# First group's first layer in two halves of 16 rows, stored lookup by lookup, with k1 split in four

## The diff under test

Group 0 is cut in two halves of 16 rows. Its lookups are in another order (first five for half 0, then five for half 1); half 0 is stored lookup by lookup from two queues, SyncE's and ScalarE's, and three of its seven windows are issued by ScalarE. The first layer of each half goes in four rounds of two pieces (the last of one). Half 1 is stored by 12 DMAs, and its first layer stands between the slots of group 0. The first-layer work of group 1 stands behind later slots of group 0 than before (P_SLOTS 24 to 39, not 8 to 27); from group 1 on the slots are as they were. `k1` is loaded and split in four column parts. The fill of `blocks` goes from GpSimd to VectorE, and group 2's first two lookups go from ahead of group 0 into it.

```diff
-XA_SLOT = 0
-X0T_SLOT = 27
-PAIR_SLOTS = [1, 3, 9, 13, 17, 19, 21]
-HI_SLOTS = [2, 6, 10, 16, 18, 20, 22]
-LO_SLOTS = [3, 7, 11, 17, 19, 21, 23]
-P_SLOTS = [8, 13, 18, 22, 23, 26, 27]
-X1_SLOT_SCA, X1_SLOT_VEC, Z0_SLOT_VEC = 30, 33, 37
+XA_SLOT = (18, 0)
+X0T_SLOT = (33, 27)
+PAIR_SLOTS = ([19, 21, 23, 27, 29, 31, 33], [1, 3, 9, 13, 17, 19, 21])
+HI_SLOTS = ([20, 22, 25, 28, 30, 32, 35], [2, 6, 10, 16, 18, 20, 22])
+LO_SLOTS = ([21, 23, 27, 29, 31, 33, 37], [3, 7, 11, 17, 19, 21, 23])
+P_SLOTS = ([24, 26, 30, 32, 34, 36, 39], [8, 13, 18, 22, 23, 26, 27])
+X1_SLOT_SCA, X1_SLOT_VEC, Z0_SLOT_VEC = (38, 30), (39, 33), (39, 37)
...
+HALF_XA, HALF_PAIRS, HALF_HI, HALF_LO, HALF_P = 2, [3, 7, 9, 11], [4, 8, 10, 12], [7, 9, 11, 13], [11, 13, 15, 17]
+HALF_X0T, HALF_X1_SCA, HALF_X1_VEC, HALF_Z0 = 13, 16, 17, 19
+HB = GB // 2
+HN = HB * D
+ROUNDS = [range(c, min(c + 2, NP)) for c in range(0, NP, 2)]
+NR = len(ROUNDS)
+HM = LM // 2
+FIRST_STORES = 4 * HM, 3 * LP
+KQ = 4
+FIRST_BY_SP = 4
+FIRST_LOOKUPS = [3, 3, 4]
...
+        def store_first(engine, k, s):
+            engine.wait_ge(first_gathered[k], 16)
+            for first, parts in ((0, LP), (M, LP // 2)):
+                m = first + HM * s + k
+                engine.dma_start(x0_rows[m:m + LM * (parts - 1) + 1:LM, 0:HB, :],
+                                 rows[64 * s:64 * s + HB * parts, 0, k]).then_inc(first_stored[0], 16)
...
+        def load_first_xq(engine, h, q):
+            for fields, at in ((32, 0), (M - 32, 1)):
+                r = x0_rows[32 * at:32 * at + fields, h * HB:(h + 1) * HB, :].rearrange("m b d -> m (b d)").rearrange(
+                    "m (j q i) -> q m j i", q=4, i=32)
+                engine.dma_start(xq[32 * q:32 * q + fields, at, 2 * h:2 * h + 2], r[q]).then_inc(first_xq_loaded[h], 16)
...
+        def load_first_windows(engine, h, c):
+            r = x0_rows[RC * c:RC * c + M, h * HB:(h + 1) * HB, :].rearrange("m b d -> m (b d)")
+            windows = bass.AP(r.tensor, r.offset, [r.ap[0], [r.ap[0][0], RC], r.ap[1]],
+                              runtime_checks=r.runtime_checks)
+            engine.dma_start(pair_hi[:, c, half(h)].bitcast(f32), windows).then_inc(first_rot_loaded[h][c // 2], 16)
...
-                if g > 0:
-                    sp.wait_ge(first_made, g * NP)
-                sp.wait_ge(rows_stored[g % 2], dmas(g, STORES))
+                if g == 1:
+                    sp.wait_ge(xa_kept, 2)
+                else:
+                    sp.wait_ge(first_made, pieces(g))
+                sp.wait_ge(rows_stored[g % 2], dmas_but_first(g, STORES))
                 at = slice(g * GB, (g + 1) * GB)
                 row = x0_rows[0:M, at, :].rearrange("m b d -> m (b d)")
                 sp.dma_start(xa[:, :], row.unsqueeze(1).to_broadcast([M, RC, GN])).then_inc(xa_loaded, 16)
...
                 for c in range(NP):
+                    if g == 1:
+                        sp.wait_ge(half_made, NR + c // 2 + 1)
...
+            def store_second():
+                for k in range(HM, LM):
+                    sp.wait_ge(first_gathered[k], 16)
+                for first, parts in ((0, LP), (M, LP // 2)):
+                    for p in range(parts):
+                        for s in range(2):
+                            m = first + p * LM + s * HM
+                            n = 64 * s + p * HB
+                            sp.dma_start(x0_rows[m:m + HM, HB:GB, :].rearrange("m b d -> b m d"),
+                                         rows[n:n + HB, 0, HM:LM]).then_inc(first_stored[1], 16)
...
+            def load_first_xa(h):
+                sp.wait_ge(first_stored[h], FIRST_STORES[h] * 16)
+                row = x0_rows[0:M, h * HB:(h + 1) * HB, :].rearrange("m b d -> m (b d)")
+                sp.dma_start(xa[:, half(h)], row.unsqueeze(1).to_broadcast([M, RC, HN])
+                             ).then_inc(first_xa_loaded[h], 16)
...
+            for h in range(2):
+                load_first_ids(h)
             sp.dma_start(w0_raw, k0_pairs.rearrange("p c o -> p (c o)")).then_inc(w0_loaded, 16)
             sp.dma_start(w0_swapped, k0_swapped.rearrange("p c o -> p (c o)")).then_inc(w0_loaded, 16)
-            sp.dma_start(k1_raw, k1_t).then_inc(k1_loaded, 16)
-            sp.dma_start(mask[:, :], block_mask).then_inc(small_loaded, 16)
+            for q in range(KQ):
+                sp.dma_start(k1_raw[:, k1_cols(q)], k1_t[:, k1_cols(q)]).then_inc(k1_loaded[q], 16)
+            for k in range(HM):
+                store_first(sp, k, 0)
+            load_first_xa(0)
+            for c in range(FIRST_BY_SP):
+                load_first_windows(sp, 0, c)
             sp.wait_ge(zeroed, 3)
-            store_rows(0)
-            load_x0(0)
-            load_xq(0)
+            for q in range(4):
+                load_first_xq(sp, 0, q)
+            store_second()
+            load_first_xa(1)
+            for c in range(NP):
+                load_first_windows(sp, 1, c)
+            for q in range(4):
+                load_first_xq(sp, 1, q)
             load_ids(2)
             store_rows(1)
             load_x0(1)
...
+            def first_gathers(h):
+                at = slice(h * HM, (h + 1) * HM)
+                pool.wait_ge(first_ids_loaded[h], 2 * 16)
+                nc.gpsimd.tensor_tensor(idx[:, 0, at], ids_sb[:, 0, at], first_starts[:, :], ALU.add
+                                        ).then_inc(first_idx_ready, 1)
+                pool.wait_ge(first_idx_ready, h + 1)
+                for k in range(h * HM, (h + 1) * HM):
+                    nc.gpsimd.indirect_dma_start(
+                        rows[:, 0, k], None, tables,
+                        bass.IndirectOffsetOnAxis(ap=idx[:, 0, k:k + 1], axis=0)).then_inc(first_gathered[k], 16)
...
+            pool.wait_ge(first_starts_loaded, 2 * 16)
+            for h in range(2):
+                first_gathers(h)
             pool.wait_ge(starts_loaded, 16)
-            for g in range(2):
-                set_idx(g)
-            for g in range(2):
-                wait_idx(g)
-                for k in range(LM):
-                    gather(g, k)
-            nc.gpsimd.memset(blocks[:, :, :, :, :].rearrange("n e j b m -> n (e j b m)"), 0.0
-                             ).then_inc(blocks_zeroed, 1)
-            pool.wait_ge(small_loaded, 16)
-            pool.wait_ge(blocks_zeroed, 1)
-            for e in range(2):
-                nc.gpsimd.tensor_copy(blocks[:, e, :, :, M:M1],
-                                      mask[:, :].unsqueeze(1).unsqueeze(3).to_broadcast([128, NT, TB, 1])
-                                      ).then_inc(blocks_set, 1)
+            set_idx(1)
+            wait_idx(1)
+            for k in range(LM):
+                gather(1, k)
             set_idx(2)
             wait_idx(2)
-            for k in range(LOOKUPS[0]):
-                gather(2, k)
             for g in range(NG):
...
+            def first_layer_half(h, i):
+                n = h * NR + i + 1
+                if h == 1 and i == 0:
+                    pe.wait_ge(z0_ready, 1)
+                pe.wait_ge(half_hi_ready, n)
+                ps = x1_ps[:, half(h)]
+                for c in ROUNDS[i]:
+                    nc.tensor.matmul(ps, w0_hi[:, c, :], pair_hi[:, c, half(h)], start=c == 0, stop=False)
+                    nc.tensor.matmul(ps, w0_lo[:, c, :], pair_hi[:, c, half(h)], start=False, stop=False)
+                pe.wait_ge(half_lo_ready, n)
+                for c in ROUNDS[i]:
+                    ins = nc.tensor.matmul(ps, w0_hi[:, c, :], half_low(i)[:, c - ROUNDS[i].start], start=False,
+                                           stop=c == NP - 1)
+                ins.then_inc(half_made, 1)
...
+                if g == 0 and s == NY // 2:
+                    pe.wait_ge(x1_hi_ready, 2)
+                    pe.wait_ge(x1_lo_ready, 2)
+                if g == 0 and s < NC:
+                    q = ((c + 1) * MC * O - 1) // (M * O // KQ)
+                    pe.wait_ge(k1_hi_ready, q + 1)
+                    pe.wait_ge(k1_lo_ready, q + 1)
...
+                    if g == 0 and s in HALF_P:
+                        first_layer_half(1, HALF_P.index(s))
+                    if g + 1 < NG and s in P_SLOTS[g > 0]:
+                        first_layer(g + 1, P_SLOTS[g > 0].index(s))
...
+            for s in range(2):
+                act.dma_start(first_starts[on_partitions(s), :], fields_of_halves(table_starts)[0][s]
+                              ).then_inc(first_starts_loaded, 16)
+            act.dma_start(ids_sb[:, 1], ids[1]).then_inc(ids_loaded[1], 16)
+            act.dma_start(starts[:, :], table_starts).then_inc(starts_loaded, 16)
+            act.dma_start(mask[:, :], block_mask).then_inc(small_loaded, 16)
+            for k in range(2):
+                store_first(act, k, 1)
             act.wait_ge(w0_added, 1)
             nc.scalar.activation(w0_hi[:, :, :].rearrange("p c o -> p (c o)"), w0_raw, ACT.Copy).then_inc(w0_hi_ready, 1)
```

(202 more changed lines are left out.)

74 lines of the change are left out of this document (41 added, 33 removed).

## The program it belongs to

```python
e = jnp.stack([tbl_0[ids[:, 0]], ..., tbl_39[ids[:, 39]]], axis=1)      # 1024 x 40 x 16
x = x0 = e
outputs = []
for k in (k0, k1, k2):
    x = jnp.einsum('bhd,bmd,ohm->bod', x, x0, k)                        # k0: 128x40x40; k1, k2: 128x128x40
    outputs.append(jnp.sum(x, axis=-1))
z = jnp.concatenate(outputs, axis=1)
h = jnp.concatenate([z, dense_ctx], axis=1)
h = jnp.maximum(h @ W_top1 + b_top1, 0.0)
h = jnp.maximum(h @ W_top2 + b_top2, 0.0)
y = h @ W_top3
```

## The kernel as it stood

| | before |
|---|---|
| time, median of 3 | 1293.21 us |
| the profiled execution's own time | 1289.06 us |
| its span in the trace | 1287.3 us |
| PE (TensorE matmul) busy | 1244.2 us, 97% |
| DVE (VectorE), ACT (ScalarE), POOL (GpSimd) busy | 80%, 81%, 76% |
| granted TensorE clock, mean | 0.997 |
| first matmul starts at | 28.85 us |
| first second-layer matmul starts at | 38.82 us |
| PE busy from 82 to 117 us | 35.00 us |

### Its profile

How to read it: one execution, slowest core, us unless ns; L and a number is a source line. 1 busy time by engine, 2 the same in 40 slices (tenths; PEclk the granted TensorE clock), 3 DMA queues, 4 the chain that set the end, 5 groups by cost and what they waited for, 6 DMA issues and landing times.

```text
span 1287.3 us, 20780 instructions
## 1 busy us (share of the span) xinstructions
PE 1244.2 (97%) x5296; PEld 996.3 (77%) x5296; DVE 1032.8 (80%) x2726; ACT 1046.2 (81%) x3523; POOL 984.4 (76%) x871
## 2 busy tenths in 40 slices
PE   0899999999999999999999999999999999999999
PEld 0678777878787887787788787778878778778877
DVE  3789999999728999999945899999992799999970
ACT  2689989999738999999946999899992899999991
POOL 7678888889718888888853888888882688888570
PEclk9899999999999999999999999999999999999999
DMA  5622222222211222222212122222220222222100
GB/s 168 208 76 73 72 68 52 57 57 70 71 42 33 74 73 74 74 73 72 66 16 68 41 56 58 72 71 74 73 74 6 69 74 73 70 60 51 43 1 1
DMA packets 158519, 83.80 MB, mean 65 GB/s; under 512 B 121727, under 2 KB 126911, under 8 KB 158144
## 3 DMA queue, kind: packets, MB, share of 16 engines
q1 hardware_dynamic: 148160, 79.84, 21.8%
q0 software_dynamic: 10240, 2.64, 2.4%
HBM read 75.85 MB, written 3.94 MB: 62 GB/s over the span
## 4 chain that ended last, share of the span: by engine, by line
PE 88%; POOL 3%; DMA 2%; SPq 2%; issue 2%; DVE 2%; ACT 1%; DVEq 0%; POOLq 0%
PE y_ps L430 21%; PE y_ps L434 21%; PE y_ps L431 21%; PE gram_ps L443 5%; PE y_ps L451 4%; PE x_ps L421 4%; PE x_ps L418 4%; PE x_ps L419 4%; POOL rows L360 2%; PE pair_ps L451 1%; POOL sums L378 1%; PE y_ps L471 1%; DVE sums L673 1%; ACT sums L561 1%; DMA rows<-in_tables,idx 1%
## 5 line engine op out<-in xcount | busy, mean ns | idle before, releaser
L561 ACT ACTIVATE sums<-y_ps,x0t 128x128 f32<-128x128 f32 x3072 | 868.2, 412 | 36.1 <-PE y_ps L434 30.1
L378 POOL TENSOR_TENSOR sums<-sums 128x512 f32<-128x512 f32 x512 | 665.9, 1301 | 209.1 <-ACT sums L561 186.5
L673 DVE SCALAR_TENSOR_TENSOR sums<-y_ps,x0t,sums 128x128 f32<-128x128 f32 x2048 | 574.6, 343 | 105.2 <-PE y_ps L434 56.4
L430 PE MATMUL y_ps<-k_hi,x_hi 128*128 128x512 f32 x1280 | 541.2, 423 | 4.9 <-ACT sums L561 3.8
L434 PE MATMUL y_ps<-k_hi,x_lo 128*128 128x512 f32 x1280 | 505.9, 395 | 0.0
L431 PE MATMUL y_ps<-k_lo,x_hi 128*128 128x512 f32 x1280 | 505.1, 395 | 0.0
L360 POOL DMA_INDIRECT rows<-in_tables,idx x320 | 311.4, 973 | 58.8 <-issue 52.9
L430 PEld LDWEIGHTS y_ps<-k_hi,x_hi 128*128 128x128 f32 x1280 | 241.7, 189 | 76.3 <-DVE sums L673 8.2
L431 PEld LDWEIGHTS y_ps<-k_lo,x_hi 128*128 128x128 f32 x1280 | 242.1, 189 | 58.0
L434 PEld LDWEIGHTS y_ps<-k_hi,x_lo 128*128 128x128 f32 x1280 | 241.2, 188 | 56.4 <-DVE x_lo L658 0.4
L545 ACT ACTIVATE pair_hi<-pair_ps 120x512 fp32r<-120x512 f32 x217 | 133.1, 613 | 82.2 <-DVE pair_ps L636 80.7
(11 more groups left out here) (49 smaller groups left out, 409.8 us busy)
## 6 DMA issues: line engine op xcount, KB each, us to landing
pair_hi<-x_rows SPq DMA_DIRECT2D x224, 240.0 KB
xa<-x_rows SPq DMA_DIRECT2D x32, 240.0 KB
rows<-in_tables,idx POOLq DMA_INDIRECT x320
blocks<-x0t SPq DMA_DIRECT2D x256, 10.0 KB
x_rows<-rows SPq DMA_DIRECT2D x192, 20.0 KB, 1.7
gram<-in_k_t SPq DMA_DIRECT2D x1, 2560.0 KB, 11.1
k_sb<-in_k_t SPq DMA_DIRECT2D x1, 2560.0 KB
xq<-x_rows SPq DMA_DIRECT2D x128, 16.0 KB
```

The source lines that it names most:

```text
L378: nc.gpsimd.tensor_tensor(total, total, more, ALU.add).then_inc(terms_added, 1)
L430: nc.tensor.matmul(ps[:, :], x1_hi[:, g % 2, n], k1_hi[:, k], start=True, stop=False)
L561: ins = nc.scalar.activation(term(j, place(s), r), y[:, o], ACT.Copy, scale=x0t[:, g % 2, j, m:m + 1])
L673: ins = nc.vector.scalar_tensor_tensor(term(j, 0, r), y[:, o], x0t[:, g % 2, j, m:m + 1], term(j, 0, r), ALU.mult, ALU.add)
```

## Expected

The prediction took TensorE to bound the steady part, untouched, so the change acts through group 0's end. Losses 4 + 3.5 + 2 + 3 = 12.5, less 0.5, gave 12 us: 1305 us, range 1296 to 1315.

## On the chip

Change in run time: +1.4%.

The changed kernel took 1310.17 us (median of 4 runs, 1308.8 to 1312.71) against 1292.2 us for the kernel before (1290.51 to 1293.39): ratio 1.0142, 95% interval 1.0121 to 1.0163, or 18 us slower. The profiled execution of the changed kernel took 1310.24 us (span 1308.4), that of before 1289.06 (span 1287.3). The traces therefore differ by 21.1 us, 3 more than the medians, since the traced execution of before was a quick one.

The account below looks back on a forecast made before the run.

Parts of the forecast that it names:

- shorter transfers: Deduction from the summed loss of 12.5 us: transfers were to be shorter, worth 0.5 us.
- The delay of the blocks: SyncE's queue, with half 1's issues ahead, reaches group 1's stores near 41 us; group 0's gram product comes 4 us late.
- The head: Start of group 0: first-half stores need only five lookups, so the first weighted chunk runs near 30 us, not 40.05.
- more pieces: Behind slot 24 of group 0: seven first-layer pieces of group 1 instead of two, costing 3.5 us.
- the clock: After TensorE's wait of some 15 us behind slot 24 the clock falls, costing 2 us.
- the hand-over to group 1: Last piece, behind slot 39, leaves x1's rounding and group 2's `xa` and windows no slots to hide in: 3 us.
- the steady part: Bound by TensorE, busy for 35.00 of 35 us in one group, and not touched by the change.
- The way to the other side: Strongest opposite case: `blocks` land when slot 24 is reached, the head's 10 us are kept: 1284 us; faster by over 0.3%: 0.12.

## Review

### Why the prediction was right

**Direction and main cause.** The forecast was slower, 1305 us in a range of 1296 to 1315; measured were 1310.2 against 1292.2. The main cause lies in group 0. TensorE works its 40 slots in program order, and behind slot 24 it has to pass the group's first gram product, a small matmul that reads the tile `blocks`. The change both delays `blocks` and packs more work behind the product. SyncE's queue issues the loads of `blocks` behind the half-group loads, group 1's loads and the late weights (`k2` and others), so the product ran at 76.84 us, not 68.01, after a wait of 15.42 us, not 1.37. With these loads issued ahead of the late weights, and all else as changed, the product ran at 67.07 and the kernel took 1300.95 us. With only the later slots for group 1's first layer, put into the kernel before, it took 1300.41 against 1290.67 us. So delay and crowding are each worth some 9 us.

**The sum.** The forecast added 12 us; the traces differ by 21.1, the medians by 18. The 9.1 us that the sum lacks against the traces are 4.8 of the delay, 0.4 behind slot 24, 3.4 of a term that was missing, and 0.5 that it took off for shorter transfers and that no stretch shows. The total came inside the range, but part of that is luck. TensorE was to reach the product at about 56 us and the blocks at 72. They came at 61.42 and 76.84, each about 5 us late, so that the wait of some 15 us came out although both of its ends were off.

**The delay of the blocks, forecast 4 us, measured 8.8.** The mechanism was right and the size too small. The forecast had SyncE's queue at group 1's stores by 41 us; it came at 45.80. Half 1's issues took 16.1 us with their waits, close to the 15 us plus landings forecast; but they began only at 29.27 us, since half 0, ahead of them in the same queue, had begun late. A shorter queue alone would not have given back all 8.8 us: group 1's last window waits in the program for TensorE's last piece of half 1. That piece ended at 53.19 us and the window was issued at 56.38, so with TensorE's pieces where they are, 3.2 us were to be had there. This is read from the trace; no run tried it.

**The head, forecast 10 us earlier, measured 2.8.** The first weighted chunk of group 0 was put near 30 us and ran at 37.27 (40.05 before). This step was the worst, and it hid because the wait swallowed it. Storing each lookup when it lands was taken to need only five lookups. But the first lookup landed 7.05 us after its issue, at 12.07 us, while the DMA engines were full (393 GB/s from 10 to 15 us), and twenty small stores on two queues then took until 18.4 to issue and 21.5 to land. `xa` left 1.0 us earlier than before. That `k1`'s load delays the lookups is argued from the trace; no run moved it.

**Behind slot 24, forecast 3.5 for more pieces, 2 for the clock and 3 for the hand-over to group 1, 8.5 us in all; measured 7.1 from the product to group 1 and 1.8 from there to group 2.** This sum was right. Five more pieces of three matmuls of 0.233 us are 3.5 us. The granted clock was 0.55 for 3.5 us behind the wait. With the loads of `blocks` moved up to just behind group 1's windows, the wait was 3.04 us, the clock stayed at 1.00, and the stretch from the product to group 1 was 18.73, not 20.19 us: about 1.5 us for the clock. The rest is the hand-over: a wait of 0.58 us in group 1's last piece and one of 1.07 us at its first slot, a second fall of the clock behind them (0.57 over 4 us), and `xa` of group 2, issued only when group 1's last piece is done (95.99 us).

**A term that was missing: 3.4 us.** The forecast took the steady part as untouched. Its instructions are untouched, but the new tile `first_starts` moved every later tile up by 32 bytes, and a steady group then takes 35.15, not 35.00 us. A tile of the same size that nothing uses, put into the kernel before, gave 35.15 us and 1297.11 against 1290.25 us, part of which is a later product and a fall of the clock in group 0; with `first_starts` declared last the changed kernel's groups went back to 35.00 us and its time to 1306.24.

**The way to the other side, blocks in time for slot 24 with the head's 10 us kept, at 1284 us,** did not come. There were only 2.8 us at the head to keep. And with the blocks early enough for a wait of only 3.04 us the kernel still took 1298.31 us against 1290.67, as the late slots and the tile places stayed.

### What to carry to other kernels

A gain at the head is kept only if every later meeting point of the first pass moves up too: before splitting a first stage, follow each load that the first group still needs, in its queue's order, and put small loads that someone waits for ahead of large ones that are needed late. Work moved into the first group has to be weighed on both sides of such a point, for what is taken from ahead of it only lengthens the wait, and what is put behind it is paid in full. A change that declares a tile in the middle moves all later ones: compare a steady stretch of both traces, and try new small tiles declared last, which gave the old pace back here.

### What the runs showed of the hardware that was not expected

The place of a tile in SBUF changed the pace of TensorE. With `x1_hi` at byte 121600 of a partition a steady group took 35.00 to 35.02 us (before, two variants of it, and the changed kernel with `first_starts` last); with it at 121632, an odd multiple of 32, it took 35.15 us (the changed kernel, two variants of it, and the kernel before with an unused tile). The matmuls that read `x1_hi` as weights grew by 2 ns in the mean (423 to 425, 395 to 397), those that read `x1_lo`, which moved by as much, did not. All later tiles moved together, so which of them does it, and whether the weights are what is slower, stays open. The Trainium skill ("SBUF — State Buffer", section "Operand start alignment") asks only that an operand starts at a multiple of its element size, and says that its runs timed nothing; 32 bytes meet that rule in both classes.

A short wait of TensorE did not settle by its length what the clock did. Waits of 3.12 us (in the changed kernel, ended at 57.68) and 3.04 us (with the blocks loaded behind group 1's windows) left the granted clock at 1.00. Waits of 2.96 us (with the unused tile) and 3.80 us (in the kernel before, ended at 47.26) were followed by 0.50. With the fall behind the 2.96 us the stretch from the product to group 1 took 15.83 us, where the kernel before took 13.09. What decided between the two was not tested, so a forecast should hold both outcomes for a wait of about 3 us.

The first-half stores took about 0.67 us each to issue (6.71 us for 10) while SyncE and ScalarE issued them side by side; half 1's took 0.46 us each (5.47 for 12), and those of a whole group in the kernel before 0.47 us (2.82 for 6), both on SyncE alone. Whether sharing or their shape makes them slow was not tested.
